# One mask product for both diagonal blocks of a two-tile attention unit

**Profile.** One profiled execution on the slowest core, in us unless ns is written; L12 is line 12 of the kernel. 1 busy time (PEld: TensorE's weight loads), 2 busy tenths in 40 slices (PEclk: granted clock), 3 DMA queues, 4 the chain that ended last, 5 costly groups with the idle time before them and its releaser, 6 DMA issues. The chain is left out here.

```text
span 1503.2 us, 37654 instructions
## 1 busy us (share of the span) xinstructions
PE 1371.4 (91%) x9814; PEld 917.6 (61%) x9815; DVE 1185.4 (79%) x4205; ACT 740.1 (49%) x1720; POOL 963.5 (64%) x719
## 2 busy tenths in 40 slices
PE   7899989999999999999999997788781899979997
PEld 4556656666666666666666665566561565546665
DVE  4977769999999999999999996888884555415444
ACT  2344446566656565665656561333332577723322
POOL 2445568888888888888888883577776000077773
PEclk9999999999999999999999998767775899989999
DMA  5775573333433343333343356976743344445553
GB/s 174 260 234 170 169 213 86 104 91 105 119 102 93 98 118 99 96 93 103 91 107 94 106 159 167 250 250 216 232 156 118 116 144 142 134 153 157 167 174 101
DMA packets 165697, 216.47 MB, mean 144 GB/s; under 512 B 20192, under 2 KB 121488, under 8 KB 165648
## 3 DMA queue, kind: packets, MB, share of 16 engines
q1 hardware_dynamic: 122544, 167.65, 37.9%
q10 hardware_dynamic: 31920, 28.06, 5.6%
q0 software_dynamic: 11184, 20.20, 5.0%
HBM read 133.44 MB, written 85.29 MB: 146 GB/s over the span
## 5 line engine op out<-in xcount | busy, mean ns | idle before, releaser
L788 POOL TENSOR_SCALAR att_shifted<-att_scaled,att_top 128x512 f32<-128x512 f32 x256 | 533.9, 2090 | 119.9 <-DVE att_top L823 73.4
L954 ACT ACTIVATE att_prob<-att_t 128x512 f32<-128x512 f32 (+3 forms) x1024 | 401.4, 438 | 277.4 <-PE att_t L886 273.5
L823 DVE CUSTOM_DVE_ANT_0 att_scaled<-att_s,table 128x512 f32<-128x512 f32 (+3 forms) x1024 | 454.8, 484 | 18.7 <-PE att_s L870 17.8
L883 PE MATMUL att_t<-ident,att_shifted 128*128 128x128 f32 x2560 | 415.9, 276 | 3.1 <-POOL att_shifted L788 3.0
L883 PEld LDWEIGHTS att_t<-ident,att_shifted 128*128 128x128 f32 x2560 | 297.8, 141 | 42.3 <-ACT att_prob L954 24.9
L834 DVE TENSOR_SCALAR att_shifted<-att_scaled,att_top 128x128 f32<-128x128 f32 (+2 forms) x768 | 272.7, 487 | 0.0
L1790 POOL DMA_INDIRECT merge_routed<-done_d,slot x128 | 126.4, 988 | 197.7 <-issue 197.7
L870 PE MATMUL att_s<-K,Q 96*128 96x512 bf16 (+3 forms) x1024 | 246.9, 302 | 2.2 <-PEq L445 1.6
L886 PE MATMUL att_t<-att_future,att_identb 128*128 128x128 bf16 x1024 | 224.1, 219 | 0.0
L899 PE MATMUL att_o<-att_prob,att_V 128*32 128x512 f32 (+3 forms) x2048 | 190.3, 444 | 1.3 <-ACT att_ctxT L932 1.3
L1235 POOL DMA_INDIRECT region_d<-feed_rows,feed_place x128 | 142.2, 1111 | 61.7 <-issue 46.4
(11 more groups left out here) (166 smaller groups left out, 1778.9 us busy)
## 6 DMA issues: line engine op xcount, KB each, us to landing
ctx_d<-att_ctxT ACTq DMA_DIRECT2D x64, 256.0 KB, 2.0
q_d<-proj_part SPq DMA_DIRECT2D x32, 384.0 KB, 2.5
k_d<-proj_part SPq DMA_DIRECT2D x32, 384.0 KB, 2.8
Q<-q_d SPq DMA_DIRECT2D x64, 192.0 KB, 2.9
K<-k_d SPq DMA_DIRECT2D x64, 192.0 KB, 3.4
exp_rows<-region_d ACTq DMA_DIRECT2D x39, 256.0 KB, 2.8
done_d<-exp_y SPq DMA_DIRECT2D x39, 256.0 KB, 2.2
proj_x<-in_x SPq DMA_DIRECT2D x16, 512.0 KB, 5.0
```

Of the source, the lines that this page charges most:

```text
L788: nc.gpsimd.tensor_scalar(shifted[:, r, :], scaled[:, r, :], 0.0, top[:, r, 0:1], ALU.max, ALU.subtract).then_inc(pooled, 1)
L823: last = nc.vector.tensor_tensor_reduce(scaled[:, r, c:c + w], s_ps[r][:, c:c + w], table[:, g, h, N - w:N], 1.0, 0.0, ALU.mult, ALU.max, ...
L883: last = nc.tensor.matmul(t_ps[u % 2][:, c:c + P], shifted[:, u % SLOTS, c:c + P], ident[:, :], start=True, stop=c not in diagonal, is_tra ...
L954: nc.scalar.activation(out, src, ACT.Exp).then_inc(exped, 1)
```

**Starting point.**

- median of 3 runs: 1507.51 us (1504.81 to 1507.83)
- the profiled execution: 1504.93 us
- its span: 1503.2 us
- TensorE (PE) busy over the span: 1371.4 us (91%)
- VectorE (DVE) busy: 1185.4 us (79%)
- ScalarE (ACT) busy: 740.1 us (49%)
- GpSimd (POOL) busy: 963.5 us (64%)
- turns, L883, 2560: 415.9 us busy, mean 276 ns
- mask products, L886, 1024: 224.1 us busy, mean 219 ns

**Task.**

```python
scores = relu(einsum('bhqd,bhkd->bhqk', q, k)) * R_hat[None]
causal = triu(ones((n, n), dtype=bool), k=1)
scores = where(causal[None, None], -inf, scores)
attn = softmax(scores / sqrt(hd), axis=-1)
ctx = einsum('bhqk,bhkd->bhqd', attn, val)
```

**Modification.** In a unit the blocks that lie on no diagonal are turned first, then the diagonal blocks; behind all turns of the unit stands one mask product. In a two-tile unit it writes both diagonal blocks, 256 columns, with `future` repeated. The second diagonal block is turned with `start=False`. One-tile units keep their one product of 128 columns and their order.

```diff
                     diagonal = [c + t * P for h, t, c in units[u]]
-                    for c in range(0, N, P):
-                        last = nc.tensor.matmul(t_ps[u % 2][:, c:c + P], shifted[:, u % SLOTS, c:c + P], ident[:, :],
-                                                start=True, stop=c not in diagonal, is_transpose=True)
-                        if c in diagonal:
-                            last = nc.tensor.matmul(t_ps[u % 2][:, c:c + P], identb[:, :], future[:, :],
-                                                    start=False, stop=True)
-                    last.then_inc(turned, 1)
+                    for c in sorted(range(0, N, P), key=lambda c: (c in diagonal, c)):
+                        nc.tensor.matmul(t_ps[u % 2][:, c:c + P], shifted[:, u % SLOTS, c:c + P], ident[:, :],
+                                         start=c != diagonal[-1] or len(diagonal) == 1, stop=c not in diagonal,
+                                         is_transpose=True)
+                    first, k = min(diagonal), len(diagonal)
+                    gap = max(diagonal) - first
+                    masked = t_ps[u % 2][:, first:first + P]
+                    mask = future[:, :]
+                    if k == 2:
+
+                        masked = t_ps[u % 2][:, first:first + gap + P].rearrange(
+                            "p (j n) -> p j n", n=P)[:, ::gap // P, :]
+                        mask = future[:, :].unsqueeze(1).to_broadcast([P, k, P])
+                    nc.tensor.matmul(masked, identb[:, :], mask, start=False, stop=True).then_inc(turned, 1)
```

**Outcome.** Run time stayed within half a per cent, down by 0.21%.

| | before | after |
|---|---|---|
| median of 20 runs each | 1507.6 us (1502.9 to 1511.25) | 1504.44 us (1498.05 to 1508.5) |
| ratio, 95% interval | | 0.9979 (0.9969 to 0.9989) |
| span of the profiled execution | 1503.2 us | 1502.9 us |
| attention stage, first turn to last | 212.9 to 908.0: 695.1 us | 213.1 to 905.1: 692.0 us |
| one attention step, mean of 58 | 10.873 us | 10.824 us |

The kernel is 3.2 us, or 0.21%, faster; the interval reaches from 0.11% to 0.31%. The two profiled spans differ by 0.3 us only, but the attention stage in them by 3.1 us: what lies outside of it scatters. Span less stage was between 804.0 and 817.5 us in the eight profiled executions of this study. The stage is the steadier measure (the changed kernel gave 692.0 and 692.4 us), and the mean step steadier still (10.824 both times).

The account below looks back on a forecast made before the run. TensorE's order of work was taken to set the pace of the 64 attention steps until VectorE takes over. Removing 384 mask products at 0.01 us each saves 4 us, giving 1504 us, range 1498 to 1509 us.

Parts of the forecast that it names:

- The size, 0.007 to 0.017 us a unit, say 0.01: Two-tile attention units: extra mask product costs 0.06 to 0.07 us, its 128 columns stream in 0.053; merging saves the difference.
- The comparison of a two-mask with a one-mask unit: TensorE's timeline before: two-tile unit with two masks 0.56 us, one-tile unit with one 0.49; extra mask about 0.07 us.
- The sum, 4 us: All 64 attention steps: 384 mask products removed, six a step, at 0.01 us each, save 4 us.
- waits of turns for ScalarE may swallow a part: Attention units: turns waiting for ScalarE may take back part of the 4 us saved; no size given.
- What it saves shortens the step, up to those 0.22 us (14 us in all), where VectorE takes over: Attention steps: TensorE's savings shorten the step up to VectorE's idle wait for scores, 0.22 us a step, 14 us in all.
- The named way to slower, 0.02 us for the jump between two blocks with a repeated operand: Merged mask product: jump between blocks costs 0.02 us, net 0.01 us longer per unit, 1511 us; chance of slower 0.14.
- the mask's own weight load to be hidden behind turns: Two-tile units on TensorE: the weight load that goes with each removed mask product was already hidden behind turns.

**Why the prediction was right in its time, and wrong in one step.**

The prediction was 1504 us, in a range of 1498 to 1509, with faster by over 0.2% as the likeliest case at 0.48; 1504.44 us was measured, a ratio of 0.9979 (0.9969 to 0.9989). That is 0.21%, so close to the border of 0.2% that it does not tell this case from the next, within 0.2% at 0.38.

- **Main cause of the measured gain.** TensorE sets the pace of most of each attention step, and each two-tile unit takes about 10 ns less of its time (9 to 12 ns by unit); in the last unit of a step, 547.4 ns in place of 556.6. Of these 9.2 ns, 6.6 come from the order. Before, a turn stood directly behind a mask product of 128 columns, and was followed after 115.0 ns in place of 108.3. The other 2.6 ns come with the merging: two products of 128 columns take 2 x 55.8 ns, one of 256 takes 109.2. With the order changed but two products kept, the step took 10.837 us, between 10.873 before and 10.824 after. With the merged product put between turns it took 10.824 us, as after, so it is not the change between float32 and bfloat16 that costs, but the product of only 128 columns directly ahead of a turn.
- **The size, 0.007 to 0.017 us a unit, say 0.01: right, but only in part for the reason given.** The prediction took it for what a separate product costs beyond its columns. The comparison of a two-mask with a one-mask unit that it rests on held the stretched turn too, which is why it came out near 10 ns though two products of 128 columns take only 2.4 ns more than one of 256. As merging removes the short product ahead of the turn, the comparison priced the change as a whole, and the time came out in spite of that reason. In the Trainium skill, TensorE: Matmul & The Clock Gate, section "Wait — 56ns, not 53.3ns?", a warm matmul has a fixed 2.5 ns over its columns; the 55.8 and 109.2 ns here agree. By that figure alone the change would have been worth an estimated 384 x 2.5 ns = 1 us.
- **The sum, 4 us: a little too large.** The six two-tile units of a step save 61 ns together, 3.9 us in 64 steps, but the attention stage fell from 695.1 to 692.0 us, by 3.1. The forecast that waits of turns for ScalarE may swallow a part held. In the first of the six the saving of about 10 ns is lost, since the next unit's first turn, which waits for ScalarE's exponential, starts at the same distance as before (0.958 us from turn to turn in both traces). The other five save 51 ns, and the step fell by 49.
- **"What it saves shortens the step, up to those 0.22 us (14 us in all), where VectorE takes over": the first half right in the main, the second wrong.** With the mask product issued twice in the four one-tile units, 223 ns more of TensorE's work a step, the step grew by 169 ns, so TensorE does set the pace, but for a stretch of 1.67 us a step that ScalarE holds. With one of the two diagonal blocks of each two-tile unit left unmasked, TensorE had 320 ns less to do a step than in the changed kernel, and the step fell by only 21 ns; with both left unmasked it had 650 ns less to do, and the step fell by 22 ns. The idle time of VectorE is no measure of the room. When scores come earlier, VectorE starts its subtractions earlier, but each of those of 128 columns ends about 80 ns behind the end of a GpSimd subtraction that overlaps it. With one block unmasked, the mean of its 128-column subtraction rose from 561 to 658 ns, with VectorE 100% busy and almost nothing gained. TensorE's turn of the third unit then started 131 ns behind the end of GpSimd's subtraction in every step, with ScalarE done 279 ns before it. VectorE and GpSimd, which waits for VectorE's maxima, hold the step at 10.80 us. The room below the kernel before was 71 ns a step (10.873 to 10.802 us), 64 x 0.071 = 4.5 us in all, and not 14. The forecast did not suffer, as it asked for less than that.
- **The named way to slower, 0.02 us for the jump between two blocks with a repeated operand:** absent. The 256-column product took 109.2 ns, less than the 111.6 ns of two of 128.

Open is why a turn directly behind a mask product of 128 columns is stretched. Each turn brings a new float32 weight load, recorded at 137 to 145 ns, and behind a product of 55 ns there is less time for it; that would fit, but no run here varied the load. The prediction also took the mask's own weight load to be hidden behind turns; no run here takes that load alone away.

**What to carry to other kernels.**

Where an engine runs back to back, small products are worth counting, and so are their neighbours: here a product of 128 columns directly ahead of a float32 turn cost the turn 6.6 ns, more than the 2.4 ns that merging two such products saved. Read such sizes from the distances between starts over many repeats, and take the mean period of the loop rather than the kernel's time, which here scattered by more than the gain. Before promising that saved work shortens the loop until another engine's idle time is used up, look whether that engine's instructions overlap those of another that they end behind, as VectorE's did with GpSimd's here; busy time can fill the room without moving anything. And where a profile names a releaser, compare the starts with the ends of all that the instruction waits for: a distance that is the same in every step tells the one that came last.

**What was not expected of the hardware.**

- A float32 turn of 128 columns was followed after 108.3 to 109.2 ns, but after 115.0 to 117.5 ns directly behind a bfloat16 mask product of 128 columns; not so behind one of 256 columns (108.3 ns). The first turn of a unit, behind scores, is followed after 111.7 to 113.4 ns where nothing holds it up, in the kernel before and the changed one alike.
- VectorE's float32 subtraction of 128 columns ended 80 ns behind the end of GpSimd's instruction in each of some 230 cases a trace, whether it had begun 0.32 or 0.65 us ahead of it.
- A product for the context (its weights are 128 rows by 32 columns) behind a mask product started 149 ns after it where the mask had 128 columns and 202 ns where it had 256, so 93 ns beyond the mask's own time (55.8 and 109.2 ns) in both cases; scores follow with no such gap (55.8 ns).
